# Low parts of three weight pieces on GpSimd and first gate products by 128 tokens, in a cross-attention and mixture-of-experts kernel

**Profile.** One profiled execution on the slowest core, in us unless ns is written; L12 is line 12 of the kernel. 1 busy time (PEld: TensorE's weight loads), 2 busy tenths in 40 slices (PEclk: granted clock), 3 DMA queues, 4 the chain that ended last, 5 costly groups with the idle time before them and its releaser, 6 DMA issues.

```text
span 1993.8 us, 44056 instructions
## 1 busy us (share of the span) xinstructions
PE 1835.2 (92%) x17380; PEld 1401.9 (70%) x17396; DVE 1390.6 (70%) x2509; ACT 865.1 (43%) x1209; POOL 601.7 (30%) x611
## 2 busy tenths in 40 slices
PE   0039999999999999999999999989999999999997
PEld 0017578668667767866866776778888888888886
DVE  5888685575566557557545644578888888888884
ACT  8564221222212212122221211357777777777773
POOL 2100211220220221122022022335655655656652
PEclk9989999999999999999999999999999999999999
DMA  9935534343433443434243245399999999999993
GB/s 377 395 96 171 148 72 109 100 102 86 106 97 75 106 118 69 112 97 103 67 106 75 54 106 143 82 344 365 353 368 360 353 370 358 354 370 349 366 367 82
DMA packets 188301, 395.45 MB, mean 198 GB/s; under 512 B 116304, under 2 KB 120432, under 8 KB 163600
## 3 DMA queue, kind: packets, MB, share of 16 engines
q1 hardware_dynamic: 163184, 334.77, 48.7%
q0 software_dynamic: 23808, 58.81, 13.5%
q10 hardware_dynamic: 1184, 0.15, 0.0%
HBM read 314.79 MB, written 55.35 MB: 186 GB/s over the span
## 4 chain that ended last, share of the span: by engine, by line
PE 89%; DVE 2%; issue 1%; DMA 1%; POOL 0%; ACT 0%; SPq 0%; DVEq 0%; POOLq 0%; ACTq 0%
PE ps L1334 54%; PE ps L1345 16%; PE ps L1517 8%; PE ps L1372 5%; PE ps L1525 2%; PE ps L1479 1%; PE ps L1420 1%; DVE W L1013 0%; DMA BIG<-in_w_gate 0%; PE ps L1484 0%; PE ps L1426 0%; DMA BIG<-in_sh_down 0%; POOL out_rows L606 0%; DVE BIG L941 0%; DVE BIG L940 0%
## 5 line engine op out<-in xcount | busy, mean ns | idle before, releaser
L1334 PE MATMUL ps<-XT,W 128*128 128x256 f16 (+1 forms) x12288 | 1114.2, 253 | 7.8 <-DVE SG L1302 3.8
L1334 PEld LDWEIGHTS ps<-XT,W 128*128 128x128 f16 x12288 | 1027.5, 98 | 92.0 <-issue 15.8
L1277 DVE SCALAR_TENSOR_TENSOR W<-BIG,W 128x2048 f16<-128x2048 f32 x192 | 435.9, 2284 | 64.7 <-ACT W L837 64.7
L837 ACT ACTIVATE W<-BIG 128x2048 f16<-128x2048 f32 x192 | 361.4, 1900 | 9.2 <-DMA BIG<-in_w_gate 8.8
L1345 PE MATMUL ps<-W,HH 128*128 128x512 f16 x1536 | 334.3, 379 | 1.8 <-DVE W L1013 1.8
L779 ACT ACTIVATE SG<-ps 128x256 f32<-128x256 f32 x128 | 49.0, 383 | 616.3 <-PE ps L1334 616.3
L1345 PEld LDWEIGHTS ps<-W,HH 128*128 128x128 f16 x1536 | 150.3, 98 | 182.9 <-issue 2.3
L257 POOL TENSOR_TENSOR expo<-expo 128x1 f32<-128x1 f32 x159 | 82.7, 520 | 633.0 <-ACT FR L708 266.5
L1192 DVE SCALAR_TENSOR_TENSOR SG<-ps,SG 128x256 f32<-128x256 f32 x128 | 54.2, 424 | 239.0 <-ACT SG L779 239.0
L539 POOL TENSOR_TENSOR rs<-ve,expo 128x1 f32<-128x1 f32 x32 | 17.6, 549 | 566.0 <-DVE ve L1034 566.0
L596 POOL DMA_INDIRECT FR<-xn_rows,gix x64 | 166.4, 2601 | 30.0 <-issue 30.0
(11 more groups left out here) (178 smaller groups left out, 1629.7 us busy)
## 6 DMA issues: line engine op xcount, KB each, us to landing
BIG<-in_w_gate SPq DMA_DIRECT2D x64, 1024.0 KB, 9.1
BIG<-in_w_up SPq DMA_DIRECT2D x64, 1024.0 KB, 8.2
BIG<-in_w_down SPq DMA_DIRECT2D x64, 1024.0 KB, 8.3
X<-in_x SPq DMA_DIRECT2D x16, 1024.0 KB, 5.0
X<-in_mask POOLq DMA_DIRECT2D x16, 1024.0 KB, 8.2
xn_rows<-FR SPq DMA_DIRECT2D x32, 512.0 KB, 3.6
out_rows<-X SPq DMA_DIRECT2D x32, 512.0 KB, 3.5
W<-in_x SPq DMA_DIRECT2D x6, 2048.0 KB, 19.6
```

The lines of the kernel that those rows point to most:

```text
L837: ac.activation(dst, stage, ACT.Copy, scale=W_SCALE).then_inc(x_hi, 1)
L1277: ve.scalar_tensor_tensor(out=lo[cut], in0=src, scalar=W_SCALE, in1=hi[cut], op0=ALU.mult, op1=ALU.subtract).then_inc(x_lo, 1)
L1334: ins = te.matmul(out_ps, a[:, k, cols], b[:, k, :], start=n == 0, stop=n == len(steps) - 1)
```

**Timings so far.**

- median time: 1992.34 us
- profiled execution: 1995.68 us, its span 1993.8 us
- PE (TensorE matmul) busy: 1835.2 us, 92%
- DVE (VectorE) busy: 1390.6 us, 70%
- ACT (ScalarE) busy: 865.1 us, 43%
- POOL (GpSimd) busy: 601.7 us, 30%
- chain that ended last: PE 89%, DVE 2% of the span
- 116 to 134 us: DVE busy 16.82 of 18.00 us, PE 11.03, ACT 14.33, POOL 0.00
- 134 to 150.2 us: DVE busy 13.47 of 16.20 us, PE 5.30, ACT 5.47, POOL 1.09; granted TensorE clock 0.50
- 150.2 to 180 us: PE busy 29.80 of 29.80 us; granted TensorE clock 0.94

**Reference program.**

```python
def _fp8_quant_dequant(x):
    amax = jnp.max(jnp.abs(x))
    scale = 448.0 / jnp.maximum(amax, 1e-12)
    q = jnp.clip(x * scale, -448.0, 448.0).astype(jnp.float8_e4m3fn)
    return q.astype(jnp.float32) / scale

x = x + fp8(layernorm(x)) @ fp8(ctx) + mask          # 4 batches, 1024 x 1024 each
n = layernorm(x)                                      # 4096 tokens, D = 1024
# router: 32 experts, 4 of them for each token, at most 160 tokens for each expert
routed = sum over its experts of w * (silu(n @ W_gate) * (n @ W_up)) @ W_down
shared = (silu(n @ shared_gate.T) * (n @ shared_up.T)) @ shared_down.T   # inner size 1024
out = x + routed + shared
```

**Modification.** Five things change between the rounding of the context and the first two columns of group 0.

- The low parts of pieces 0 to 2 are made on GpSimd, in two instructions each (scale in place, then subtract), ahead of `rstd2(0)`. VectorE makes only piece 3, after `xt_lo`.
- ScalarE makes the high parts of pieces 0 and 1 between the scaled context tiles, no longer after all of them.
- The second lifted context buffer is `lift_x`, since its old place lies in the weights' space; ScalarE waits for the rounding of x before it writes there.
- The transposes of the second tile go to PSUM banks 2 and 3, and wait for the cross sum to be read, not for the first tile's low parts.
- In group 0 the first two gate products are made by 128 tokens each, the first tile's before the second tile is ready.

```diff
-        lift_ctx = [HH[:, :].bitcast(F32), W[:, 24576:28672].bitcast(F32)]
+        lift_ctx = [HH[:, :].bitcast(F32), lift_x]
+        POOL_SPLITS = 3
+        def xt_bank(j, h):
+            return PS[(2 if j else 6) + h][:, :]
...
             add_mask(0, 0)
+            ch.close()
+            for n in range(POOL_SPLITS):
+                stage = sw_slot(n)[1]
+                m, k0, k, ih = SW_PIECES[n]
+                cut = (slice(None), slice(k0, k0 + k), slice(ih * 512, (ih + 1) * 512))
+                pool.wait_ge(sw_hi, n + 1)
+                ch.link(gp.tensor_scalar(stage, stage, W_SCALE, None, ALU.mult))
+                gp.tensor_tensor(SW[m][1][cut], stage.rearrange("p (k i) -> p k i", k=k), SW[m][0][cut],
+                                 ALU.subtract).then_inc(sw_lo, 1)
             rstd2(0)
...
                 ctx_scaled(ctx0[m])
+                if m == 1:
+                    act.wait_ge(d_q, 2)
...
             ctx0_scaled(1)
+            split_hi(0)
             xq_evac(0)
             ctx0_scaled(2)
+            split_hi(1)
             ctx0_scaled(3)
-            for n in range(4):
-                split_hi(n)
+            split_hi(2)
+            split_hi(3)
...
             shift(0, 1)
-            split_lo(0)
-            split_lo(1)
             xt_lo(0, 0)
             xt_lo(0, 1)
-            for n in range(2, 4):
+            for n in range(POOL_SPLITS, 4):
                 split_lo(n)
...
                     if j == 0:
                         pe.wait_ge(a_xq, 2 * f + h + 1)
                     else:
-                        pe.wait_ge(d_xl, 4 * f + h + 1)
+                        pe.wait_ge(d_x2, h + 1)
...
                 if isinstance(g, int) and g == 0:
-                    pe.wait_ge(d_xl, 4)
+                    for j in range(NT):
+                        pe.wait_ge(d_xl, 2 * j + 2)
+                        toks = slice(j * P, (j + 1) * P)
+                        for ic in range(2):
+                            product(PS[ic][:, toks], SW[0], [view[:, :, toks] for view in xT], KD,
+                                    slice(ic * P, (ic + 1) * P), 0 if j == 0 and ic == 0 else None)
...
-                    product(PS[ic % 2][:, 0:G], SW[0], xT, KD, cols, ic if first else None)
+                    if not (isinstance(g, int) and g == 0 and ic < 2):
+                        product(PS[ic % 2][:, 0:G], SW[0], xT, KD, cols, ic if first else None)
```

More of the change, by code:

```diff
@@ L737, in xt_hi @@
                         ac.activation(xT[0][:, 4 * h:4 * h + 4, j * P:(j + 1) * P],
-                                      PS[6 + h][:, :].rearrange("p (k t) -> p k t", k=4), ACT.Copy,
+                                      xt_bank(j, h).rearrange("p (k t) -> p k t", k=4), ACT.Copy,
                                       scale=X_SCALE).then_inc(a_xh, 1)
@@ L1054, in xt_lo @@
                     ve.scalar_tensor_tensor(out=xT[1][:, 4 * h:4 * h + 4, j * P:(j + 1) * P],
-                                            in0=PS[6 + h][:, :].rearrange("p (k t) -> p k t", k=4), scalar=X_SCALE,
+                                            in0=xt_bank(j, h).rearrange("p (k t) -> p k t", k=4), scalar=X_SCALE,
                                             in1=xT[0][:, 4 * h:4 * h + 4, j * P:(j + 1) * P],
@@ L1396, in xt_transpose @@
                     else:
-                        pe.wait_ge(d_xl, 4 * f + h + 1)
+                        pe.wait_ge(d_x2, h + 1)
                     for k in range(4):
-                        ins = te.transpose(PS[6 + h][:, k * P:(k + 1) * P], xn[j][:, (4 * h + k) * P:(4 * h + k + 1) * P],
+                        ins = te.transpose(xt_bank(j, h)[:, k * P:(k + 1) * P], xn[j][:, (4 * h + k) * P:(4 * h + k + 1) * P],
                                            identf[:, :])
```

**Predicted.** VectorE's rounding was taken to set the pace before the shared-expert products. With turns, products start 10.7 us late; 3.2 us more of matmuls makes a loss of about 14 us, less up to 2: 2004.5 us, range 1989 to 2012 us.

**Outcome.** The edit cost 0.93% of the run time.

| | before | after |
|---|---|---|
| median time | 1992.34 us (1991.47 to 1993.89, 5 runs) | 2011.68 us (2008.20 to 2012.02, 5 runs) |
| ratio after to before | | 1.0093, 95% interval 1.0083 to 1.0104 |
| profiled execution, its span | 1995.68 us, 1993.8 us | 2011.68 us, 2010.1 us |
| PE / DVE / ACT / POOL busy | 1835.2 / 1390.6 / 865.1 / 601.7 us | 1836.0 / 1407.4 / 864.4 / 636.6 us |

The account below looks back on a forecast made before the run.

Parts of the forecast that it names:

- The engines take turns: During context rounding, GpSimd's pieces and VectorE's two-SBUF-operand or double-speed instructions were assumed to alternate, ending rounding or roots 16.2 us later.
- The size of GpSimd's work: Splitting weights on GpSimd from about 113.5 us: at least 5.4 us a piece, 16.2 us for three.
- The gain of the own banks and of the lighter VectorE queue: Between rounding and the first gate product: products start near 144.7 us, 5.5 us earlier, before GpSimd's cost.
- The 128-token products: First gate products on TensorE: 96 matmuls of 128 tokens replace 48 of 256, estimated 9.8 us, 3.2 us more.
- 2 us less for turns that overlap with work from PSUM: On VectorE's path: the loss of about 14 us shrinks by up to 2 us where turns overlap with PSUM work.
- The roots queueing on GpSimd: The second layer norm's two reciprocal roots queue behind GpSimd's three pieces; they, or the rounding, end 16.2 us later.

**Why the prediction was right, and where its terms were off.**

Main cause: three pieces of weights were split on GpSimd while VectorE rounded the context, and wide arithmetic instructions of the two engines did not run side by side. Six rounding instructions of VectorE took 22.7 us longer in sum, on the path to the first shared-expert product. The kernel went from 1992.34 to 2011.68 us; with the three low parts put back on VectorE and all else of the change kept, it took 1992.09 us, and the rounding ended 22.9 us earlier than in the changed kernel.

The rounding is made of one-pass instructions (one operand, 1.22 us for 2048 elements, double speed beside the others) and of instructions with two operands in SBUF (2.29 us). A piece on GpSimd is a scaling in place and a subtraction.

- **The engines take turns.** The prediction assumed this, since no instruction of the kernel before showed it, and it held for the arithmetic that was moved. With one piece on GpSimd in place of three, only the two instructions that met it were stretched, to 6.41 and 6.02 us, and the kernel took 1998.72 us. With the three pieces moved behind the rounding no instruction of it was stretched. With GpSimd filling memory for about the same time instead of computing, the two-operand instructions kept their 2.29 us, and only one-pass ones waited (1.22 to 2.98 us, for one); the kernel took 1996.08 us. The Trainium skill, page "SBUF — State Buffer", section "Who interferes with whom", says that two SBUF inputs contend with a GpSimd instruction that reads and not with one that only writes, and that a 2-port mode contends with GpSimd. The run with the fills agrees, if the one-pass instructions at 1.22 us are taken to be in such a mode. The page also says that whoever starts first keeps the ports for the whole instruction while the other is held. Behind the first scaling the one-pass instruction was held so: less its own 1.22 us it started at 120.6, as the scaling ended (120.73). A two-operand one behind the second scaling started at 131.2 us, before that scaling's recorded end at 133.09; there the trace differs from the page, and the trace decides.
- **The size of GpSimd's work** was the mis-sized term: at least 5.4 us a piece, 16.2 us for three, from the 1.80 us of a fill taken as one pass. A piece takes 9.4 us undisturbed (5.4 scaling, 4.1 subtraction). VectorE lost 22.7 and not three times 9.4 us, mostly since the two-operand instructions behind the second and third scaling were let go some 2 us before its recorded end: they were stretched by 2.82 and 3.24 us, the one-pass instruction behind the first by 5.19. The first product started at 167.76 us, where the prediction had 161. This is why the time lies near the upper end of the range.
- **The gain of the own banks and of the lighter VectorE queue** was put at 5.5 us from the end of rounding to the first product, and was 5.35 us (16.53 to 11.18).
- **The 128-token products** were put at 3.2 us more and cost 0.2 us from the first product to the third column. The changed kernel's 96 small matmuls took 10.08 us less the 2.79 us that 24 wide ones take elsewhere in it, so 7.3 us, against 7.26 us for the first 48 wide ones before; the estimate of 9.8 us was too high. The comparison is fair, as in both kernels the first 4.0 us of these products ran at the lower of the two clocks (granted 0.50 and 0.52, that is 1.2 GHz) and the rest at 2.4 GHz. That is also what parts the 7.26 us of the first 48 from the 5.41 us of the next 48, which ran at 2.4 GHz throughout; the prediction took the two rows together. With the fills, where only the first 1.0 us was at the lower clock, the 96 small ones took 5.9 us.
- **2 us less for turns that overlap with work from PSUM** did not appear: GpSimd had finished at 150.4 us, before that work began at 157.4.
- **The roots queueing on GpSimd** (the layer norm's, behind the three pieces), named as an equal way for the delay to come, played no part: they waited 10.29 us for VectorE.

The forecast was 2004.5 us and the range 1989 to 2012 us, so the measured time lies only 0.3 us inside it. The mechanism was right; that the number was no further off is partly luck, since small products priced 3.0 us too high hid part of GpSimd work priced 6.5 us too low.

The terms account for 17.8 us at the third column of the first group, the median for 19.3. In the four variants, too, the median moved 1.8 to 2.9 us more than that point did: by -0.9 us for -2.7 with the low parts back on VectorE, +5.8 for +3.8 with one piece on GpSimd, +3.1 for +0.55 with the fills, and +18.0 for +15.1 with the pieces behind the rounding. Where these last 2 us come from stays open. The intervals of the ratios, some 2 to 3 us to each side, cover much of it. That all five point the same way says less than it seems, since all five points are measured against one execution of the kernel before, which took 1995.68 us, 3.3 us above that kernel's median. Behind the third column this execution took 1829.8 us and that of the changed kernel 1828.3 us, so these two traces show no further loss there.

**What to carry to other kernels.**

Before moving work from VectorE to GpSimd to fill an idle engine, look at what VectorE does at that moment. Here two-operand work from SBUF and double-speed one-pass work waited for each wide arithmetic instruction of GpSimd that it met, so what was moved off the path came back on it: 22.7 us for the 6.7 us of VectorE's own work that was taken away. Moving the pieces behind the rounding did not save the idea: VectorE lost nothing, but TensorE then waited 6.27, 8.06 and 3.40 us for GpSimd, which takes 9.4 us a piece, and the kernel took 2010.95 us. A stretched duration in a timeline can be a wait: compare it with the same instruction elsewhere before calling the engine busy. Without GpSimd's part the rest of the change started the first product 3 us earlier, but its median of 1992.09 us beside 1992.95 is hardly a gain.

**What the runs showed of the hardware that was not expected.**

- GpSimd's scaling in place, one operand of 2048 float32 elements, is slower (5.4 us) than its subtraction of two operands (4.1 us). The Trainium skill, page "GPSIMD Engine Reference", section "Engine selection", puts one-input work at roughly line rate; VectorE takes 1.22 us for a one-input pass over as many 32-bit elements, and the measurement decides. For the two-input sum of 2048 float32 elements the same page of the Trainium skill, section "Elementwise — side-by-side cycle accounting", has 4497 ns; the subtraction here, which writes f16, took 4.05 us.
- In turn with VectorE the scaling spans 6.70 to 7.29 us; less its wait for the VectorE instruction under way (1.65, 2.06 and 1.47 us) it is 5.2 us each time.
- A fill of 4096 elements on GpSimd beside two-operand work of VectorE took about 4 us and slowed none of it.
